# A transformer layer on eight cores: the order of the first transfers on SyncE's queue

## The chip, the cores and the metric

The kernel runs on all 8 cores of one Trainium2 chip, four on each of its two dies. Core c works on batch c // 2 and on every second row of it, and no data passes between cores. The time is that of the slowest core in device microseconds, the median of several runs.

## What is computed

One layer in float32: attention and then a feed-forward network, each with a residual and a layer norm behind it. The input has 4 batches of 512 rows of 256.

```python
q  = (x @ w_q + b_q).reshape(b, t, 16, 128)
kv = (x @ w_down + b_down) @ w_up + b_up           # latent of 64, then 4 k heads and 4 v heads
q, k = rmsnorm(q, qn_w), rmsnorm(k, kn_w)          # then rotary embedding (tables cos, sin)
s = q[head 0, :64] . k[head 0, :64], causal        # each row keeps its 64 best keys, and itself
scores = tanh(q . k / sqrt(128) / 30) * 30 + alibi + mask
y = softmax(scores) @ v;  y = y * sigmoid(y @ gate_w + gate_b)
x = layernorm(x + y @ w_o + b_o)
x = layernorm(x + gelu(x @ w1q.T + b1) @ w2q.T + b2)   # w1q, w2q ternary
```

## The kernel before

Every engine has its own stream, an order of calls written out by hand, and semaphores tie them. The work on q and k is cut into 13 units (`UNITS`): unit 0 is head 0 of q (`project(0)`), unit 1 is k group 0, units 2 and 3 are heads 1 to 3 of q for the two blocks of 128 own rows, and so on. For each unit TensorE projects into PSUM, ScalarE squares and sums (`measure`, L763), VectorE or GpSimd multiply by the tables (`rotated_cos` L423, `rotated_sin` L436) and add (`rotated_sum` L448), GpSimd takes the root (L1194, L1200), the unit is scaled (L456, or in ScalarE's copy, L777), TensorE turns it (L584) and ScalarE stores it (L786).

The first stretch, engine by engine, in the order of the streams:

- SyncE (SP, L465 to L490) issues x with w_down in two halves (L469), trig (L470), w_up (L471). It then waits until VectorE has split the biases into a high and a low part (`bias_split`) and for two sets of memsets, and issues four transfers that lay bias rows from SBUF into SBUF (L477, L478; 128 pieces of 64 or 32 bytes each). Then come wq's pieces 1 to 4 (L481), the constants (L483), bias rows of the layer, distances, gate_w, w_o and the residual rows. One queue serves all of them. Much later it loads w1 and w2 (L493, L494).
- ScalarE (L847 to L849) issues the small columns with the biases, the norm weights (broadcast to 128 partitions), and x of the own rows with wq's first piece, 384 KB. Its queue is another one; the 16 DMA engines are the same. Then it stores the latent (L857), makes the high part of w_up (L865), the lower operand of the latent (L860), and measures.
- TensorE (L737): 6 pairs of filler matmuls, `latent()` on x and w_down, 18 pairs of filler matmuls (`keep_busy`), `project(0)` (needs wq's first piece, and from L552 on the bias rows), `project(1)` (needs the latent's parts, w_up's high and low parts of its first 128 columns, and the bias rows in `wB`), `project(2)`, `project(3)`, and so on to the selection scores.
- VectorE (L1146): `bias_parts`, `signs` on the norm weights, five `table_rows` (L945: trig times norm weights), `latent_low` (L951), `up_high` (L957), two `table_rows`, `up_low` (L962), `up_low_rest` (L967), the last `table_rows`, then the products of unit 0 and of unit 1, the sum and the scaling of unit 1, and from L981 on the top-k selection (16 rounds for each of two blocks).
- GpSimd (L1221): memsets, mean square and root of unit 0, `rotated_sum(0)` (L448), `unit_scaled(0)`, mean squares and roots of units 1, 2 and 3.

The waits in front of a table, and the first wait for the bias rows:

```python
dve.wait_ge(nw_signed, 2)          # table_rows
dve.wait_ge(trig_loaded, 16)
...
if i == 0 and a == 0:              # project
    pe.wait_ge(brow_in, 32)
```

Of the kernel before, what the change touches and what calls it, by code (L numbers as in the profile page):

```python
# [28 lines left out]
KD = DIM // P  # L29
# [7 lines left out]
TQ = T // STRIDE  # L37
# [89 lines left out]
def layer_program(nc, x_down, x_wq, rows, w_up, w_o, gate_w, w1, w2, small, norm_w, table, dist, trig, out):  # L127
    with ExitStack() as ctx:  # L128
        def sb(name, shape, dt=F32):
            return ctx.enter_context(nc.sbuf_tensor(name, shape, dt))  # L130

        def sem(name):
            return ctx.enter_context(nc.semaphore(name))
# [4 lines left out]
        xwq = sb("x_queries_T_and_w_q", [P, KD * (TQ + NQ)])  # L138
        wup = sb("w_up_twice", [P, 2 * NK])
# [72 lines left out]
        trig_in = th_flat[:, 0:(NT + NQT) * HD].rearrange("p (c n h) -> p c n h", c=2, n=NT + NQT)  # L212
# [49 lines left out]
        wup_in = sem("wup_in")  # L262
# [4 lines left out]
        trig_loaded = sem("trig_loaded")  # L267
        nw_loaded = sem("nw_loaded")
        nw_signed = sem("nw_signed")
        wq_in = [sem(f"wq_in{i}") for i in range(5)]  # L270
# [189 lines left out]
        WQ_AT = [KD * HD * sum(WQ_HEADS[:i]) for i in range(6)]  # L460
# [4 lines left out]
        @block.sync  # L465
        def _(sp):
            for k in range(KD):
                at = slice(k * (T + P), (k + 1) * (T + P))
                sp.dma_start(xkd[:, at], x_down[:, at]).then_inc(xk_in[k], 16)  # L469
            sp.dma_start(trig_in.rearrange("p c n h -> p (c n h)"), trig).then_inc(trig_loaded, 16)  # L470
            sp.dma_start(wup[:], w_up).then_inc(wup_in, 16)  # L471

            sp.wait_ge(bias_split, 1)
            sp.wait_ge(setup_pool, 3)
            sp.wait_ge(setup_dve, 2)
            for part in range(2):
                sp.dma_start(brow_q[part:part + 1, :].bitcast(F32), bhl[:, part, 0:NQ // P].bitcast(F32)).then_inc(brow_in, 16)  # L477
                sp.dma_start(wB[LATENT + part:LATENT + part + 1, :].bitcast(F32), bhl[:, part, BC:].bitcast(F32)).then_inc(bup_in, 16)  # L478
            for i in range(1, 5):
                at = slice(KD * TQ + WQ_AT[i], KD * TQ + WQ_AT[i + 1])  # L480
                sp.dma_start(xwq[:, at], x_wq[:, at]).then_inc(wq_in[i], 16)  # L481
                if i == 1:
                    sp.dma_start(con[:, 0:C_OFFDIAG], table[:, 0:C_OFFDIAG]).then_inc(con_in, 16)  # L483
            for part in range(2):
                sp.dma_start(brow[part:part + 1, :].bitcast(F32), bhl[:, part, NQ // P:BC].bitcast(F32)).then_inc(layer_bias_in, 16)
            sp.dma_start(con[:, C_OFFDIAG:C_END], table[:, C_OFFDIAG:C_END]).then_inc(offdiag_in, 16)
            sp.dma_start(D[:], dist).then_inc(D_in, 16)
            sp.dma_start(gw[:], gate_w).then_inc(gw_in, 16)
            sp.dma_start(wo[:], w_o).then_inc(wo_in, 16)
            sp.dma_start(res[:], rows).then_inc(res_in, 16)  # L490

            sp.wait_ge(projected, NU)
            sp.dma_start(wraw[:, 0, :], w1).then_inc(w1_in, 16)  # L493
            sp.dma_start(wraw[:, 1, :], w2).then_inc(w2_in, 16)  # L494
            for j in range(NQT):
                sp.wait_ge(y_done[j], 1)
                sp.dma_start(out[P * j:P * (j + 1), :], y[:, j, :]).then_inc(y_out, 16)
            sp.wait_ge(y_out, 16 * NQT)
# [256 lines left out]
        def _(act):  # L755
# [90 lines left out]

            act.dma_start(cols[:], small).then_inc(cols_in, 16)  # L847
            act.dma_start(nw, norm_w.partition_broadcast(P)).then_inc(nw_loaded, 16)
            act.dma_start(xwq[:, 0:KD * TQ + WQ_AT[1]], x_wq[:, 0:KD * TQ + WQ_AT[1]]).then_inc(wq_in[0], 16)  # L849
            def halve_gate_bias():  # L850
                act.wait_ge(cols_in, 16)
                nc.scalar.mul(gb, gb, 0.5).then_inc(gb_halved, 1)
# [440 lines left out]
```

## Time and profile before

| | |
|---|---|
| median of 3 runs | 133.28 us (132.35 to 133.28) |
| the profiled execution | 131.79 us |
| its span, first to last instruction, slowest core (core 5) | 129.6 us |
| spans of the 8 cores | 126.4 to 129.6 us |
| busy on core 5 | TensorE 92%, its weight loads 77%, VectorE 70%, ScalarE 59%, GpSimd 48% |
| DMA, core 5 | 10.81 MB, mean 83 GB/s, nearly all of it in the first quarter |

A row of the timeline is: start in us, duration in us, engine, line, operation, output<-inputs, count, and in brackets the idle time of the engine just before it and what ended it. "SPq" and "ACTq" are the sequencers that issue a transfer; the duration there is that of the issue, not of the transfer. Line 503 is the helper that records every matmul. A row of busy times by stretch is: from and to in us, length, busy us (and count) of TensorE, its weight loads, VectorE, ScalarE and GpSimd, then TensorE's granted clock as a share of 2.4 GHz, the DMA engines' share and GB/s. A landing time is given as the least, the median and the greatest from issue to landing, in us.

### The profile page before, as it was taken

The page shows a single profiled execution, that of the slowest core. Times are in us where ns is not written, and L with a number is a line of the kernel's source. Part 1 is how long each engine was busy: PE and PEld are TensorE (multiplying, and loading weights), DVE is VectorE, ACT ScalarE, POOL GpSimd, SP SyncE. Part 2 cuts the span into 40 slices and gives each one's busy share as a digit, 9 for nine tenths or more (in the row PEclk, how much of TensorE's full clock was granted, in tenths as well). Part 3 has the DMA queues.
Part 4 walks back from the last instruction along what each step waited for, and adds up shares of the span by engine and source line. Part 5 has one row for each costly group of instructions (what it writes and reads, how often), then busy time and mean ns, then how long its engine had stood idle before and what let it go on. Part 6 is the DMA issues. An engine that isn't in the chain of part 4 may idle for free.

```text
span 129.6 us, 2343 instructions; the slowest of 8 cores (126.4 to 129.6 us)
## 1 busy us (share of the span) xinstructions
PE 118.9 (92%) x735; PEld 100.2 (77%) x735; DVE 91.3 (70%) x235; ACT 76.3 (59%) x226; POOL 62.5 (48%) x73
## 2 busy tenths in 40 slices
PE   6779999799899898999999999999999999989940
PEld 6229988358559376999998999999998898859930
DVE  5104848299999999998568668682995853469851
ACT  3102456858798748988798758755435732526401
POOL 8300048999999887594599533027114400030020
PEclk9999999999999999999999999999999999999995
DMA  3999999996000000990000000000000000000002
GB/s 49 227 230 296 328 292 282 318 313 235 5 3 0 0 5 0 273 336 38 0 8 3 0 0 0 5 0 0 0 0 0 5 0 0 0 0 5 0 0 81
DMA packets 3899, 10.81 MB, mean 83 GB/s; under 512 B 1328, under 2 KB 1840, under 8 KB 3376
## 3 DMA queue, kind: packets, MB, share of 16 engines
q1 hardware_dynamic: 3456, 9.99, 25.5%
q10 hardware_dynamic: 432, 0.68, 2.6%
q8 instruction: 6, 0.10, 0.3%
q14 instruction: 5, 0.04, 0.1%
HBM read 10.38 MB, written 0.26 MB: 82 GB/s over the span
## 4 chain that ended last, share of the span: by engine, by line
PE 47%; issue 10%; DVE 6%; POOL 4%; POOLq 1%; ACT 0%; DVEq 0%
PE psum L503 42%; PE psum L669 3%; PE psum L584 3%; DVE softcapped L1029 1%; POOL rotation_terms L436 1%; POOL rotated L448 1%; POOL rotation_terms L423 1%; POOL ln_rstd L1219 1%; DVE distance L1020 1%; DVE bn_stats L1101 1%; DVE rotation_terms L436 1%; POOLq L128 1%; DVE qT_hi_lo L1034 0%; DVE rotated L456 0%; DVE kT_hi_lo L1034 0%
## 5 line engine op out<-in xcount | busy, mean ns | idle before, releaser
L503 PE MATMUL psum<-V_and_twos,probs 128*128 128x129 f32 x192 | 24.3, 276 | 0.0
L503 PEld LDWEIGHTS psum<-V_and_twos,probs 128*128 128x128 f32 x192 | 22.9, 192 | 0.8 <-ACT probs L818 0.7
L448 POOL TENSOR_TENSOR rotated<-rotation_terms 128x512 f32<-128x512 f32 (+2 forms) x12 | 14.5, 1214 | 10.8 <-issue 7.6
L503 PE MATMUL psum<-w_o,y_gated 128*128 128x256 f32 x64 | 16.5, 382 | 0.0
L503 PE MATMUL psum<-x_queries_T_and_w_q 128*128 128x512 f32 (+2 forms) x40 | 15.7, 516 | 0.5 <-ACT unrotated L777 0.5
L763 ACT ACTIVATE squares<-psum 128x128 bf16<-128x128 f32 x48 | 12.7, 306 | 4.3 <-PE psum L503 4.3
L1200 POOL TENSOR_TENSOR rstd<-mean_squares,minus_half 128x4 f32<-128x4 f32 (+2 forms) x13 | 14.7, 1133 | 0.7
L1029 DVE SCALAR_TENSOR_TENSOR softcapped<-distance,softcapped 128x640 f32<-128x640 f32 x16 | 13.9, 882 | 1.5 <-ACT softcapped L809 1.5
L1214 POOL TENSOR_SCALAR rope_tables<-x_queries_T_and_w_q,w_half_scale 128x512 f32<-128x512 f32 x4 | 7.0, 1742 | 16.0 <-DVE w_half_scale L1048 11.8
L503 PEld LDWEIGHTS psum<-ones_square 128*128 128x128 f32 x80 | 12.9, 250 | 2.3 <-DVE ones_square L917 1.0
L503 PE MATMUL psum<-ones_square 128*128 128x128 f32 x80 | 13.1, 336 | 1.0 <-DVE ones_square L917 1.0
L818 ACT ACTIVATE probs<-softcapped 128x640 f32<-128x640 f32 x16 | 11.6, 738 | 2.3 <-DVE softcapped L1029 2.0
L503 PE MATMUL psum<-qT_hi_lo,kT_hi_lo 128*128 128x512 f32 (+3 forms) x72 | 12.8, 327 | 0.0
L503 PEld LDWEIGHTS psum<-w_o,y_gated 128*128 128x128 f32 x64 | 11.3, 190 | 1.4 <-DVE y_gated L1092 0.3
L503 PEld LDWEIGHTS psum<-qT_hi_lo,kT_hi_lo 128*128 128x128 f32 x72 | 11.3, 188 | 1.2 <-issue 0.2
L1219 POOL TENSOR_TENSOR ln_rstd<-ln_var,minus_half 128x2 f32<-128x2 f32 x2 | 1.8, 924 | 21.0 <-DVE ln_var L1109 21.0
L503 PEld LDWEIGHTS psum<-x_queries_T_and_w_q 128*128 128x128 f32 x40 | 6.7, 190 | 5.8 <-issue 3.1
L763 ACT ACTIVATION_READ_ACCUMULATOR squares<-psum 128x1 f32 x48 | 10.9, 237 | 0.0
L1194 POOL TENSOR_SCALAR mean_squares<-sum_squares 128x4 f32<-128x4 f32 (+2 forms) x13 | 3.1, 236 | 14.4 <-ACT squares L763 13.4
L503 PE MATMUL psum<-y_T,gate_w 128*128 128x256 f32 x32 | 9.8, 389 | 0.0
L996 DVE MATCH_REPLACE8 sel_work<-top,sel_work 128x256 f32<-128x256 f32 (+1 forms) x16 | 8.6, 543 | 0.0
L994 DVE MAX8 top<-sel_work 128x8 f32<-128x256 f32 (+1 forms) x16 | 8.4, 553 | 0.2
(114 smaller groups left out, 247.2 us busy)
## 6 DMA issues: line engine op xcount, KB each, us to landing
w_o<-in_w_o SPq DMA_DIRECT2D x1, 2048.0 KB, 18.2
x_queries_T_and_w_q<-in_w SPq DMA_DIRECT2D x2, 1024.0 KB, 8.6
x_queries_T_and_w_q<-in_x_wq SPq DMA_DIRECT2D x3, 512.0 KB, 8.9
gate_w<-in_gate_w SPq DMA_DIRECT2D x1, 1024.0 KB, 12.7
x_keys_T_and_w_down<-in_x_down SPq DMA_DIRECT2D x2, 320.0 KB, 5.3
w_up_twice<-in_w_up SPq DMA_DIRECT2D x1, 512.0 KB, 11.8
softcapped<-in_trig SPq DMA_DIRECT2D x1, 384.0 KB, 9.8
x_queries_T_and_w_q<-in_x_wq ACTq DMA_DIRECT2D x1, 384.0 KB, 10.9
```

What stands on the lines that cost most here:

```text
L448: ops.tensor_tensor(s, rot[:, i % 2, 0, 0:HD * n], rot[:, i % 2, 1, 0:HD * n], ALU.add).then_inc(added[i], 1)
L503: return pe.matmul(o, lhsT, rhs, start=start, stop=stop, skip_group_check=True)
L584: m = pe.transpose(o, qn[:, i % 2, HD * n:HD * (n + 1)], ident)
L669: m = pe.transpose(yT_ps[:, P * j:P * (j + 1)], yq[:, s % 2, j, :], ident)
L763: m = nc.scalar.activation(sq[:, i % 2, HD * n:HD * (n + 1)], unit_psum(i)[:, HD * n:HD * (n + 1)], ACT.Square, accum_out=ssq[:, i, n:n + 1])
L818: nc.scalar.activation(live(pr[:, s % 2, :]), halves(capped_head(s)), ACT.Exp, scale=SOFTCAP).then_inc(probs_done, 1)
L994: nc.vector.max(top8[:, j, :], v).then_inc(topk_link[j], 1)
L996: nc.vector.match_replace(v, top8[:, j, :], v, TAKEN).then_inc(topk_link[j], 1)
L1029: nc.vector.scalar_tensor_tensor(v, D[:].rearrange("p (k c) -> p k c", c=STEP), -slope(s) / SOFTCAP, v, ALU.mult, ALU.add).then_inc(biased ...
L1194: nc.gpsimd.tensor_scalar(msq[:, i, 0:n], ssq[:, i, 0:n], 1.0 / HD, RMS_EPS, ALU.mult, ALU.add).then_inc(msq_done, 1)
L1200: nc.gpsimd.tensor_tensor(rstd[:, i, 0:n], msq[:, i, 0:n], mhalf[:, 0:n], ALU.pow).then_inc(rstd_done, 1)
L1214: nc.gpsimd.tensor_scalar(below[:, 0, :], wraw[:, i, o], wscale[:, 2 + i:3 + i], None, ALU.is_lt).then_inc(compared, 1)
```

## The change

Three transfers change places. SP issues x of the own rows with wq's first piece as its third transfer, and ScalarE no longer does. trig and w_up leave their places ahead of SP's wait for the split biases; w_up is issued behind the four bias row transfers, trig behind w_up. Nothing else differs.

```diff
                 sp.dma_start(xkd[:, at], x_down[:, at]).then_inc(xk_in[k], 16)
-            sp.dma_start(trig_in.rearrange("p c n h -> p (c n h)"), trig).then_inc(trig_loaded, 16)
-            sp.dma_start(wup[:], w_up).then_inc(wup_in, 16)
-
+            sp.dma_start(xwq[:, 0:KD * TQ + WQ_AT[1]], x_wq[:, 0:KD * TQ + WQ_AT[1]]).then_inc(wq_in[0], 16)
             sp.wait_ge(bias_split, 1)
             sp.wait_ge(setup_pool, 3)
             sp.wait_ge(setup_dve, 2)
             for part in range(2):
                 sp.dma_start(brow_q[part:part + 1, :].bitcast(F32), bhl[:, part, 0:NQ // P].bitcast(F32)).then_inc(brow_in, 16)
                 sp.dma_start(wB[LATENT + part:LATENT + part + 1, :].bitcast(F32), bhl[:, part, BC:].bitcast(F32)).then_inc(bup_in, 16)
+            sp.dma_start(wup[:], w_up).then_inc(wup_in, 16)
+            sp.dma_start(trig_in.rearrange("p c n h -> p (c n h)"), trig).then_inc(trig_loaded, 16)
             for i in range(1, 5):
                 at = slice(KD * TQ + WQ_AT[i], KD * TQ + WQ_AT[i + 1])
                 sp.dma_start(xwq[:, at], x_wq[:, at]).then_inc(wq_in[i], 16)
...
             act.dma_start(nw, norm_w.partition_broadcast(P)).then_inc(nw_loaded, 16)
-            act.dma_start(xwq[:, 0:KD * TQ + WQ_AT[1]], x_wq[:, 0:KD * TQ + WQ_AT[1]]).then_inc(wq_in[0], 16)
```

## Rows read from the trace of the kernel before

**Rows 1.** Spans of the cores, with the mean granted clock.
```profile
core 0: 129.4 us, clock 0.982
...
core 5: 129.6 us, clock 0.988
core 6: 129.2 us, clock 0.979
core 7: 126.4 us, clock 0.993
```

**Rows 2.** Timeline, VectorE: start of the selection on cores 5, 6, 7.
```profile
25.22 0.42 DVE L981 TENSOR_TENSOR sel_work<-psum,constants 128x256 f32<-128x256 f32 x1 [2.90 <-PE psum L503]
...
24.81 0.42 DVE L981 TENSOR_TENSOR sel_work<-psum,constants 128x256 f32<-128x256 f32 x1 [2.90 <-PE psum L503]
...
22.02 0.43 DVE L981 TENSOR_TENSOR sel_work<-psum,constants 128x256 f32<-128x256 f32 x1 [2.90 <-PE psum L503]
```

**Rows 3.** Timeline, GpSimd: the sum of unit 0 on cores 5, 0, 6, 7.
```profile
18.70 0.73 POOL L448 TENSOR_TENSOR rotated<-rotation_terms 128x256 f32<-128x256 f32 x1
...
18.51 0.73 POOL L448 TENSOR_TENSOR rotated<-rotation_terms 128x256 f32<-128x256 f32 x1
...
18.28 0.73 POOL L448 TENSOR_TENSOR rotated<-rotation_terms 128x256 f32<-128x256 f32 x1
...
15.50 0.72 POOL L448 TENSOR_TENSOR rotated<-rotation_terms 128x256 f32<-128x256 f32 x1
```

**Rows 4.** Timeline, VectorE on core 6: tables to the products of unit 0.
```profile
12.86 1.23 DVE L945 TENSOR_TENSOR rope_tables<-softcapped,sel_work 128x256 f32<-128x256 f32 x5 [2.81 <-DMA softcapped<-in_trig]
...
14.91 0.23 DVE L957 CAST w_up_hi_hi<-w_up_twice 128x128 fp32r<-128x128 f32 x1
...
15.73 0.28 DVE L962 TENSOR_TENSOR w_up_lo_bias<-w_up_twice,w_up_hi_hi 64x128 fp32r<-64x128 f32 x1
...
17.78 0.41 DVE L423 TENSOR_TENSOR rotation_terms<-psum,rope_tables 128x256 f32<-128x256 f32 x1
```

**Rows 5.** Timeline, TensorE on core 6: wait for bias rows, first w_up matmul.
```profile
15.34 0.33 PE L503 MATMUL psum<-h_hi_lo,ones_r 128*128 128x128 f32 x1 [0.54 <-DMA h_hi_lo<-biases_hi_lo]
...
16.32 0.33 PE L503 MATMUL psum<-w_up_hi_hi,latent_T_hi_lo 128*128 128x128 f32 x1
```

**Rows 6.** Timeline, SP's queue on core 6: the issues.
```profile
1.63 0.42 SPq L470 DMA_DIRECT2D softcapped<-in_trig  x1
...
4.63 0.52 SPq L477 DMA_DIRECT2D h_hi_lo<-biases_hi_lo  x1
...
9.10 0.67 SPq L481 DMA_DIRECT2D x_queries_T_and_w_q<-in_x_wq  x1
```

**Rows 7.** Timeline, ScalarE: w_up's landing on cores 6, 0, 5.
```profile
14.79 0.95 ACT L865 ACTIVATE w_up_hi_hi<-w_up_twice 128x896 fp32r<-128x896 f32 x1 [4.55 <-DMA w_up_twice<-in_w_up]
...
14.82 0.95 ACT L865 ACTIVATE w_up_hi_hi<-w_up_twice 128x896 fp32r<-128x896 f32 x1 [3.01 <-DMA w_up_twice<-in_w_up]
...
13.90 0.95 ACT L865 ACTIVATE w_up_hi_hi<-w_up_twice 128x896 fp32r<-128x896 f32 x1 [3.38 <-DMA w_up_twice<-in_w_up]
```

**Rows 8.** Core 5: issue and landing time of w2; the page's row of out.
```profile
49.80 0.43 SPq L494 DMA_DIRECT2D x_queries_T_and_w_q<-in_w  x1
...
DMA to landing us min/median/max: 9.6/9.6/9.6
...
out<-rotation_terms SPq DMA_DIRECT2D x2, 128.0 KB, 1.8
```

**Rows 9.** Core 1: L448, L981, a stretch's busy times and clock; core 6's stretch.
```profile
16.13 0.72 POOL L448 TENSOR_TENSOR rotated<-rotation_terms 128x256 f32<-128x256 f32 x1
...
23.90 0.42 DVE L981 TENSOR_TENSOR sel_work<-psum,constants 128x256 f32<-128x256 f32 x1 [4.18 <-PE psum L503]
...
16.00:17.00 1.00, 1.00 (x3) 0.62 (x2) 0.43 (x3) 0.59 (x5) 0.83 (x3) 0.50 0.99 316
...
16.00:17.00 1.00, 0.90 (x9) 0.76 (x8) 1.00 (x3) 0.88 (x5) 0.00 (x0) 1.00 0.99 315
```

## The prediction

> **What bounds the kernel now.** I read the page first: TensorE is busy for most of the span, which invites the reading that only fewer matmuls would help. I then read the chain of work that ended last. It reaches back only to the middle of the span, so it says nothing of the first microseconds, where this change acts. The third view is the list of spans by core [rows 1]: the eight cores run the same instructions and differ by 3.2 us, core 7 at 126.4 and core 5 at 129.6 us. What differs between them is therefore the start. The timeline of VectorE gives the moment at which the top-k selection begins (L981, `store_selection(0, True)`): 25.22 us on core 5, 24.81 on core 6, 22.02 on core 7 [rows 2]. Taken from the spans, 104.4 us remain on each of the three. So nothing behind the selection's start absorbs a delay ahead of it: each us there is a us at the end, and core 7 shows it over 3 us.
>
> The next step back is GpSimd's `rotated_sum(0)` (L448): 18.70 us on core 5, 18.28 on core 6, 15.50 on core 7 [rows 3]. To L981 it is 6.52, 6.53 and 6.52 us. The code says why: GpSimd adds and scales unit 0, then takes the roots of units 1 and 2; ScalarE's copy of unit 2 waits for the last of these and stands ahead of the store of kT, which the selection scores need. So the question is when `rotated_sum(0)` can start. It needs the root of unit 0 and VectorE's three rotation products of unit 0.
>
> VectorE gets to these in a fixed order, and this is what the reader is to see in [rows 4], core 6. The first table of cosines waits for trig (L945, idle 2.81 us, released by the DMA) and starts at 12.86. Behind it in the same stream stand five tables (1.23 us), the low half of the latent (L951), the high half of w_up (L957), two tables, the low half of w_up (L962, 15.73 to 16.01), more of that, the last table, and the products of unit 0, which end at 17.78 + 0.41 = 18.19. No idle time stands before any of these. From trig's landing, then, L962 is done after 3.15 us and the products after 5.33 us, and GpSimd starts 0.09 us behind that. On core 6 trig has no slack at all. On core 5 the sum would start at 18.70 for any landing of trig up to 18.70 - 5.42 = 13.3.
>
> **The change, part by part.** No computation and no byte is added or removed; three transfers change places.
>
> (a) wq's first piece (384 KB) leaves ScalarE's queue and stands third on SP's. It lands earlier, as it no longer shares the way with trig. On core 6 the project(0) matmuls that need it run without a wait already, and only the next matmul waits, for the bias rows [rows 5]. Worth nothing by itself. ScalarE issues one DMA less, in front of a stretch in which it idles.
>
> (b) The four bias row transfers were issued behind trig and w_up (896 KB); now only behind wq's first piece. They land earlier. What waits for them is project(0) on core 6: 0.54 us before the matmul at 15.34 [rows 5]. That wait goes. But the stall moves: project(1) (16.32) needs w_up's low half from VectorE, and this comes 3.15 us after trig.
>
> (c) w_up and trig go behind the bias rows. These wait for the split biases, so SP issues the first only at 4.63 and is through with the four when it issues wq's second piece, at 9.10 on core 6 [rows 6]. w_up now takes that place, and trig the one behind. Trig was issued at 1.63: over 7 us later. Everything further on SP's queue (wq's other pieces, the constants and so on) is issued some 0.9 us later, two issues of 0.42 us and their gaps [rows 6]; their users come late enough that I cost it at nothing: project(2) has TensorE's queue of project(1) in front of it, which is late itself, and the constants are first used by the identity behind two products of unit 1. If that cover were gone, it would cost those 0.9 us.
>
> **When does trig land?** No row shows it; I bound it in two ways, on core 6. First by issue: w1 and w2, 2048 KB on a queue with nothing in front, land 9.6 us after w2's issue; a lone 128 KB transfer takes 1.8 us, so 7.8 us are left for the bytes, 262 GB/s [rows 8]. For 896 KB that is 3.4 + 1.8 = 5.2 us, from 9.10: 14.3. Second by work: before, the slowest DMA engine was through with x, the norm weights, trig, wq's first piece and w_up when w_up landed, 14.79 [rows 7]. The same bytes now stand ahead of trig's landing, only with trig last. So 14.8 if the queue never runs dry. Both must hold, so I take the later, 14.8. Below it: if the bias issues take only their first one's 0.52 us each, w_up goes at 6.8 and trig lands at 12.0 by the first count: no loss. Above it: the queue runs dry for a whole fixed 1.8 us: 16.6.
>
> At 14.8 the sum of unit 0 starts at 14.8 + 5.42 = 20.2 instead of 18.28 on core 6, 1.9 us later: 129.2 + 1.9 = 131.1. Core 0: 14.8 on the same ground [rows 7], 20.2 against 18.51 [rows 3]: 129.4 + 1.7 = 131.1. Core 5: 13.9, 19.3 against 18.70: 129.6 + 0.6 = 130.2. So the slowest core ends at 131.1, 1.5 us above its 129.6. The profiled execution took 131.79, 2.2 us around its span: it would be 133.3. It lies below all three timed runs (132.35 to 133.28, median 133.28); the same 1.5 us on their median gives 134.8.
>
> The Trainium skill, "DMA: Bandwidth & Descriptors", section "Rules for kernel authors", says to issue a DMA early and wait late, since its fixed cost then overlaps. It speaks against part (c), as the rows do. Its section "Anatomy of one DMA" has about 2.0 us plus bytes at 436 GB/s for GpSimd's path: 4.1 us for 896 KB, an estimate by which trig would land at 13.2 on core 6 and the time would stay near 133.3. The rows here show 262 GB/s with all eight cores loading, so the trace does not bear that rate out.
>
> **The rivals.**
>
> *The clock falls as well.* Without the rows' wait TensorE would be through with project(0) before 16.32 - 0.54 = 15.8 on core 6 and wait for 14.8 + 3.15 = 17.95. On core 1, where it waited like this, the granted clock stood at 0.50, the lower level of 1.2 GHz, at 16 to 17 us, and from L448 to L981 it took 7.77 us and not 6.52 [rows 9]: 1.25 us more. Against it: core 6 waited 0.54 us too [rows 5], and its row of the same stretch has 1.00 [rows 9]. If it falls on a slow core: 134.8 + 1.25 = 136.1.
>
> *Trig is hidden anyway.* If it lands by 13.2 on the slow cores, the loss on core 6 is 13.2 + 5.42 - 18.28 = 0.3 us, under core 5's span: 133.3. For it: SP's first bias issue took 0.52 us, but all four 4.47 us [rows 6]; with less in the queue ahead of them they may go faster. Against it: the bytes.
>
> *Faster.* One mechanism: the bias rows' wait before project(0). It is worth 0.54 us on core 6, and 1.25 more where the clock falls behind it, as on core 1. If it is such a core that makes 133.28 out of 131.79, the time falls to about 131.8. It decides only if trig lands before 12.86 - 0.54 = 12.3 on core 6, as otherwise VectorE is late in its place. In the profiled execution it would give nothing, as core 5 ends last and does not wait there.
>
> *The change does nothing*, as neither the rows nor trig are on a path: that is excluded on core 6, where the idle time before both is in the rows [rows 4, 5], and lies in the hidden case otherwise.
>
> **How the numbers follow.** Forecast without the fall of the clock: 0.5, 133.9 to 135.8 (trig between 14.0 and 15.8 on core 6). With the fall: 0.17, around 136.1. Hidden: 0.27, 133.0 to 133.8. Faster: 0.06, 131.8. The latest landing, 16.6, gives 22.0 - 18.28 = 3.7 us on core 6, 132.9, 3.3 above 129.6: 136.6. This is the upper end; the lower one is 133.2, inside the hidden case, as leaving out a part of it and the faster one makes some 0.15, and a small part stands above. One per cent, 1.3 us, is about what a measurement tells from no change. The forecast's 1.5 lies just above that bound: of its 0.5 I put 0.38 above, and with the fall 0.17, so slower 0.55; same 0.12 + 0.27 = 0.39; faster 0.06.
>
> **What would show it.** Right: on the slow cores VectorE's idle time before the first L945 ends at 14 to 15.5 and is put down to trig; L957 follows with no wait for w_up; TensorE idles before the first w_up matmul; no wait for the bias rows is left; L981 starts 1 to 2 us later and 104.4 us before the end. Wrong: trig lands before 13.3; or the start moves and the end does not; or the latent, which needs only x, comes earlier than before because ScalarE's queue carries less, which would shift all of this forward.

## The result: slower, by at least twice the forecast loss

The changed kernel takes 136.39 us (median of four runs, 136.14 to 136.44) against 133.28 before. By these medians it loses 3.1 us, or 2.3%; the ratio on record, which compares the executions themselves, is 1.0279, 95% interval 1.0224 to 1.0335, and ratios are what the experiments below are measured by. Executions in which one die ran longer at a lower clock are left out of every ratio. The profiled execution took 136.44 us against 131.79 of the one before. Behind the changed lines the line numbers are lower by one: L945, L951, L957, L962 and L981 of before are L944, L950, L956, L961 and L980.

Spans of the cores, with the mean granted clock, against [rows 1]:

```profile
core 0: 133.0 us, clock 0.971
core 1: 133.3 us, clock 0.987
core 2: 132.8 us, clock 0.986
core 3: 132.1 us, clock 0.974
core 4: 131.1 us, clock 0.994
core 5: 134.1 us, clock 0.964
core 6: 130.7 us, clock 0.995
core 7: 134.5 us, clock 0.962
```

Core 7, the fastest of [rows 1] at 126.4 us, is now the last. Only cores 4 and 6 end at or under the forecast 131.1.

The timeline of VectorE on core 7 answers to [rows 4] and [rows 2] (start and duration in us; in brackets the idle time before it and what ended it), with GpSimd's sum of unit 0 as in [rows 3]:

```profile
16.50 1.23 DVE L944 TENSOR_TENSOR rope_tables<-softcapped,sel_work 128x256 f32<-128x256 f32 x5 [7.70 <-DMA softcapped<-in_trig]
...
18.55 0.23 DVE L956 CAST w_up_hi_hi<-w_up_twice 128x128 fp32r<-128x128 f32 x1
...
19.36 0.28 DVE L961 TENSOR_TENSOR w_up_lo_bias<-w_up_twice,w_up_hi_hi 64x128 fp32r<-64x128 f32 x1
...
30.42 0.42 DVE L980 TENSOR_TENSOR sel_work<-psum,constants 128x256 f32<-128x256 f32 x1 [4.54 <-PE psum L503]
...
21.91 0.72 POOL L448 TENSOR_TENSOR rotated<-rotation_terms 128x256 f32<-128x256 f32 x1 [3.82 <-DVE rotation_terms L423]
```

VectorE waits 7.70 us for trig, then runs the same stream in the same time: low half of w_up done 3.14 us after trig (3.15 before), GpSimd's sum 5.41 us after it (5.42 before). But from L448 to L980 it is 8.51 us and not 6.52. Behind the selection nothing changed: 134.5 - 30.42 = 104.1 us to the end. The same on core 6, where trig landed early and that stretch kept its length (26.33 - 19.81 = 6.52 us; 130.7 - 26.33 = 104.4):

```profile
14.40 1.23 DVE L944 TENSOR_TENSOR rope_tables<-softcapped,sel_work 128x256 f32<-128x256 f32 x5 [5.76 <-DMA softcapped<-in_trig]
...
26.33 0.42 DVE L980 TENSOR_TENSOR sel_work<-psum,constants 128x256 f32<-128x256 f32 x1 [2.90 <-PE psum L503]
```

The chain that ended last, which before reached back only to the middle of the span, now begins at the start and leads through trig (start, duration, what; shorter pieces left out):

```profile
0.73 3.79 DMA bias_columns<-in_small
5.52 1.25 SPq L476
6.81 1.47 SPq L475
9.58 6.82 DMA softcapped<-in_trig
...
19.79 7.69 PE psum L503 x26
```

The bias columns land, SP issues the four rows, trig is issued at 9.58 and lands 6.82 us later. SP's queue on core 7, against [rows 6]:

```profile
4.97 0.51 SPq L475 DMA_DIRECT2D h_hi_lo<-biases_hi_lo  x1
5.52 1.25 SPq L476 DMA_DIRECT2D w_up_lo_bias<-biases_hi_lo  x1
6.81 1.47 SPq L475 DMA_DIRECT2D h_hi_lo<-biases_hi_lo  x1
8.33 0.59 SPq L476 DMA_DIRECT2D w_up_lo_bias<-biases_hi_lo  x1
8.96 0.57 SPq L477 DMA_DIRECT2D w_up_twice<-in_w_up  x1
9.58 0.43 SPq L478 DMA_DIRECT2D softcapped<-in_trig  x1
```

From the first row to w_up it is 3.99 us, little less than the 4.47 that core 6 took before. Over the eight cores the same distance is 2.6 to 4.0 us now and was 2.5 to 4.5 before: with less in the queue ahead of them the issues went hardly faster.

**What the queue did meanwhile.** Busy times by stretch on core 7 (columns: stretch, length, TensorE's busy time and matmuls, granted clock, busy share of the 16 DMA engines, GB/s):

```profile
9.00:10.00 1.00, 1.00 (x4) 0.50 0.14 10
10.00:11.00 1.00, 1.00 (x6) 0.50 0.81 33
11.00:12.00 1.00, 1.00 (x8) 0.62 0.34 29
12.00:13.00 1.00, 1.00 (x12) 1.00 0.69 221
...
18.00:19.00 1.00, 0.00 (x0) 0.79 0.96 299
19.00:20.00 1.00, 0.21 (x1) 0.50 0.95 336
```

For three microseconds, 9 to 12, the core's DMA engines moved 10 to 33 GB/s, on core 6 of before 261 to 336. The DMA view of that window says what they moved, for core 7 of after and for core 6 of before:

```profile
DMA packets 271, 0.07 MB, mean 24 GB/s; under 512 B 256, under 2 KB 256, under 8 KB 271
```

```profile
DMA packets 431, 0.87 MB, mean 290 GB/s; under 512 B 177, under 2 KB 177, under 8 KB 431
```

In both windows packets under 512 bytes go by, 256 and 177. By their size I take them for the bias rows, 4 to 8 KB a transfer. Before, large packets ran beside them. Now hardly any did. The four rows of core 7 landed 4.6, 4.4, 3.8 and 2.5 us after their issue, the last at 10.8. The Trainium skill, "DMA: Bandwidth & Descriptors", section "Rules for kernel authors", says that a transfer under 64 KB is mostly overhead and that many small ones should be joined into one. The trace agrees: 0.07 MB in three microseconds here.

It is not shown that the rows' packets held the engines up. w_up's bytes came only from about 12 us on, 3 us after its issue and over 1 us after the last row had landed. A load that is issued with nothing in front of it needs most of that time too. This is w1 on core 5 of before, its issue and then the stretches behind it (columns as above):

```profile
49.43 0.33 SPq L493 DMA_DIRECT2D x_queries_T_and_w_q<-in_w  x1
...
51.00:52.00 1.00, 0.56 (x5) 1.00 0.25 57
52.00:53.00 1.00, 1.00 (x11) 1.00 0.88 319
```

In stretches of a quarter of a microsecond its first bytes show at 51.75, 2.3 us after the issue. So the larger part of the gap on core 7 is this: between 1.63 and 8.96 us SP issued nothing large, as it waited for the biases and then issued the rows, and w_up's first bytes then took 3 us to come, where w1's took 2.3. The gap also differs by core. In stretches of one microsecond from 8 to 12 us the engines moved less than 100 GB/s four times on core 5, three times on cores 2 and 7, twice on 0, 1 and 6, once on 3 and 4.

**What TensorE did.** It waits for w_up's low half, which comes behind trig on VectorE. Its first matmul on w_up, cores 7, 2 and 4:

```profile
19.79 0.45 PE L503 MATMUL psum<-w_up_hi_hi,latent_T_hi_lo 128*128 128x128 f32 x1 [3.93 <-DVE w_up_lo_bias L961]
```

```profile
19.24 0.30 PE L503 MATMUL psum<-w_up_hi_hi,latent_T_hi_lo 128*128 128x128 f32 x1 [2.73 <-DVE w_up_lo_bias L961]
```

```profile
18.14 0.30 PE L503 MATMUL psum<-w_up_hi_hi,latent_T_hi_lo 128*128 128x128 f32 x1 [1.38 <-DVE w_up_lo_bias L961]
```

This one wait sorts the cores. After 0.98 us (core 6) and 1.38 (core 4) the granted clock stayed at 1.00 and L448 to L980 took 6.52 and 6.53 us. After 2.73 us (core 2), 2.90 (1), 3.93 (7), 4.09 (3), 5.04 (0) and 5.50 (5) it fell to 0.50, the level of 1.2 GHz, and the stretch took 7.44, 7.45, 8.51, 8.37, 7.83 and 8.88 us: 0.9 to 2.4 us more. This is the loss seen on core 1 in [rows 9], now on six cores.

### The profile page after: what moved, and what is told of

Read it like the earlier page. It is cut to its first block, busy times and chain, and to the rows that moved or that the text cites. A ratio compares the mean times of both kernels' runs of the same rounds, so it can differ in the third digit from the quotient of the medians.

```text
span 134.5 us, 2343 instructions; the slowest of 8 cores (130.7 to 134.5 us)
## 1 busy us (share of the span) xinstructions
PE 119.6 (89%) x735; PEld 101.0 (75%) x735; DVE 90.7 (67%) x235; ACT 76.2 (57%) x226; POOL 62.5 (47%) x73
## 4 chain that ended last, share of the span: by engine, by line
PE 53%; DVE 20%; issue 11%; DMA 8%; SPq 3%; ACT 1%; POOL 1%; POOLq 1%; DVEq 0%
PE psum L503 47%; DVE sel_work L995 7%; DVE top L993 6%; DMA softcapped<-in_trig 5%; PE psum L584 3%; DMA bias_columns<-in_small 3%; PE psum L669 3%; SPq L475 1%; SPq L476 1%; DVE softcapped L1028 1%; POOL ln_rstd L1218 1%; DVE rope_tables L944 1%; DVE bn_stats L1100 1%; DVE sel_work L980 1%; DVE latent_T_hi_lo L950 1%
## 5 line engine op out<-in xcount | busy, mean ns | idle before, releaser
L448 POOL TENSOR_TENSOR rotated<-rotation_terms 128x512 f32<-128x512 f32 (+2 forms) x12 | 14.5, 1215 | 14.6 <-issue 7.6
L763 ACT ACTIVATE squares<-psum 128x128 bf16<-128x128 f32 x48 | 12.7, 297 | 9.4 <-PE psum L503 9.4
L503 PE MATMUL psum<-x_queries_T_and_w_q 128*128 128x512 f32 (+2 forms) x40 | 17.5, 566 | 0.1
L503 PE MATMUL psum<-w_o,y_gated 128*128 128x256 f32 x64 | 16.5, 382 | 0.0
L1028 DVE SCALAR_TENSOR_TENSOR softcapped<-distance,softcapped 128x640 f32<-128x640 f32 x16 | 13.9, 883 | 1.5 <-ACT softcapped L809 1.5
L503 PEld LDWEIGHTS psum<-ones_square 128*128 128x128 f32 x80 | 11.9, 233 | 2.1 <-DVE ones_square L916 1.0
L503 PE MATMUL psum<-ones_square 128*128 128x128 f32 x80 | 12.1, 318 | 1.0 <-DVE ones_square L916 1.0
L503 PE MATMUL psum<-qT_hi_lo,kT_hi_lo 128*128 128x512 f32 (+3 forms) x72 | 12.9, 328 | 0.0
L503 PEld LDWEIGHTS psum<-x_queries_T_and_w_q 128*128 128x128 f32 x40 | 7.7, 215 | 6.1 <-issue 4.3
L763 ACT ACTIVATION_READ_ACCUMULATOR squares<-psum 128x1 f32 x48 | 10.8, 229 | 0.0
L1193 POOL TENSOR_SCALAR mean_squares<-sum_squares 128x4 f32<-128x4 f32 (+2 forms) x13 | 3.2, 245 | 15.2 <-ACT squares L763 14.4
L503 PE MATMUL psum<-w_up_hi_hi,latent_T_hi_lo 128*128 128x128 f32 (+1 forms) x20 | 6.4, 342 | 3.9 <-DVE w_up_lo_bias L961 3.9
## 6 DMA issues: line engine op xcount, KB each, us to landing
gate_w<-in_gate_w SPq DMA_DIRECT2D x1, 1024.0 KB, 12.6
```

The costliest lines, as they stand in the source:

```text
L448: ops.tensor_tensor(s, rot[:, i % 2, 0, 0:HD * n], rot[:, i % 2, 1, 0:HD * n], ALU.add).then_inc(added[i], 1)
L503: return pe.matmul(o, lhsT, rhs, start=start, stop=stop, skip_group_check=True)
L763: m = nc.scalar.activation(sq[:, i % 2, HD * n:HD * (n + 1)], unit_psum(i)[:, HD * n:HD * (n + 1)], ACT.Square, accum_out=ssq[:, i, n:n + 1])
L1028: nc.vector.scalar_tensor_tensor(v, D[:].rearrange("p (k c) -> p k c", c=STEP), -slope(s) / SOFTCAP, v, ALU.mult, ALU.add).then_inc(biased ...
L1193: nc.gpsimd.tensor_scalar(msq[:, i, 0:n], ssq[:, i, 0:n], 1.0 / HD, RMS_EPS, ALU.mult, ALU.add).then_inc(msq_done, 1)
```

## The experiments

Each ratio is to the kernel before, timed beside it on the same chip. Theory: the loss is part (c), trig behind the four rows; the landing costs one part, and TensorE's clock, which falls in the wait, another. Rivals: part (a); w_up's place; SP's wait for the biases by itself; and the chain through trig without a clock.

**The parts alone.** `wq_piece_alone` is the kernel before with part (a) only:

```diff
+            sp.dma_start(xwq[:, 0:KD * TQ + WQ_AT[1]], x_wq[:, 0:KD * TQ + WQ_AT[1]]).then_inc(wq_in[0], 16)
             sp.dma_start(trig_in.rearrange("p c n h -> p (c n h)"), trig).then_inc(trig_loaded, 16)
...
-            act.dma_start(xwq[:, 0:KD * TQ + WQ_AT[1]], x_wq[:, 0:KD * TQ + WQ_AT[1]]).then_inc(wq_in[0], 16)
```

> Part (a) alone: wq's first piece third on SP's queue, trig and w_up behind it and ahead of the wait, as before. My theory (only the place of trig and w_up behind the bias rows costs) expects trig to land no more than about 1 us later than before and the time within 1% of 133.3 us (ratio 0.99 to 1.01). A rival (moving wq's piece off ScalarE's queue costs by itself, as one queue is slower than two) expects 1.5% or more of the loss of 2.8%.

Measured: 132.6 us, ratio 1.0019 (0.9978 to 1.0061). Part (a) is worth nothing by itself that these runs can tell, as the prediction had it.

`behind_rows_alone` is the kernel before with w_up and trig behind the four rows, wq's first piece still on ScalarE's queue:

```diff
-            sp.dma_start(trig_in.rearrange("p c n h -> p (c n h)"), trig).then_inc(trig_loaded, 16)
-            sp.dma_start(wup[:], w_up).then_inc(wup_in, 16)
...
+            sp.dma_start(wup[:], w_up).then_inc(wup_in, 16)
+            sp.dma_start(trig_in.rearrange("p c n h -> p (c n h)"), trig).then_inc(trig_loaded, 16)
             for i in range(1, 5):
```

> Part (c) alone: w_up and trig behind the four bias row transfers, wq's first piece stays on ScalarE's queue. My theory expects nearly the whole loss: ratio 1.02 to 1.03, SP's queue near dry (under 100 GB/s) at some time between 9 and 12 us, the first table at 14.5 to 16.5 us. The rival that wq's piece carries the loss expects a ratio under 1.01.

Measured: 135.4 us, ratio 1.0252 (1.0171 to 1.0332), nearly the whole loss. The tables start at 13.4 to 15.5 us. The near dry queue that was expected shows on cores 1, 2, 5 and 6 only. On cores 0, 3, 4 and 7 no stretch of one microsecond from 8 to 13 us is under 130 GB/s, and yet core 3 ends at 132.7 us, against 133.0 of the last. So a late core does not need a dry queue: the late issue and the wait behind it were enough there. Core 3's wait, and its selection 8.93 us behind a sum that started at 19.48:

```profile
17.36 0.44 PE L502 MATMUL psum<-w_up_hi_hi,latent_T_hi_lo 128*128 128x128 f32 x1 [2.56 <-DVE w_up_lo_bias L961]
...
28.41 0.42 DVE L980 TENSOR_TENSOR sel_work<-psum,constants 128x256 f32<-128x256 f32 x1 [4.96 <-PE psum L502]
```

**Which of the two transfers.** `trig_in_front` is the changed kernel with trig back ahead of the wait, w_up still behind the rows:

```diff
             sp.dma_start(xwq[:, 0:KD * TQ + WQ_AT[1]], x_wq[:, 0:KD * TQ + WQ_AT[1]]).then_inc(wq_in[0], 16)
+            sp.dma_start(trig_in.rearrange("p c n h -> p (c n h)"), trig).then_inc(trig_loaded, 16)
             sp.wait_ge(bias_split, 1)
...
-            sp.dma_start(trig_in.rearrange("p c n h -> p (c n h)"), trig).then_inc(trig_loaded, 16)
```

> The changed kernel, with trig put back in front of SP's wait; only w_up stays behind the bias rows. Trig should land by 11 to 12 us. Theory one (the stream of VectorE is held by trig) expects the first table at 11 to 12, then a wait for w_up: w_up has 512 KB to move after an issue near 8.8, so 12.5 to 14 us, and the low part of w_up is done 1.2 us after that, at 14 to 15.3: TensorE hardly waits, ratio 0.99 to 1.005. A rival (anything behind the rows costs the same, as the queue runs dry either way) expects 1.015 to 1.03.

Measured: 132.6 us, ratio 1.0006 (0.9965 to 1.0046). The whole loss is gone. On core 5 the tables are done early and VectorE waits for w_up behind them, which the kernel can bear:

```profile
12.01 1.23 DVE L944 TENSOR_TENSOR rope_tables<-softcapped,sel_work 128x256 f32<-128x256 f32 x5 [2.83 <-DMA softcapped<-in_trig]
15.32 0.23 DVE L956 CAST w_up_hi_hi<-w_up_twice 128x128 fp32r<-128x128 f32 x1 [1.29 <-DMA w_up_twice<-in_w_up]
...
25.20 0.43 DVE L980 TENSOR_TENSOR sel_work<-psum,constants 128x256 f32<-128x256 f32 x1 [2.90 <-PE psum L503]
```

The selection starts at 25.20, as on core 5 before (25.22). The clock fell on core 2 alone, which still ends at 128.6 us.

`w_up_in_front` is the mirror image: w_up back ahead of the wait, only trig behind the rows.

```diff
             sp.dma_start(xwq[:, 0:KD * TQ + WQ_AT[1]], x_wq[:, 0:KD * TQ + WQ_AT[1]]).then_inc(wq_in[0], 16)
+            sp.dma_start(wup[:], w_up).then_inc(wup_in, 16)
             sp.wait_ge(bias_split, 1)
...
-            sp.dma_start(wup[:], w_up).then_inc(wup_in, 16)
```

> The changed kernel, with w_up put back in front of SP's wait and only trig behind the rows: the mirror of the run with trig in front, which was as fast as before (ratio 1.0006). If trig's place alone carries the loss, as it stands at the head of VectorE's stream, trig is issued at about 8.5 and lands at 12.5 to 14.5 (384 KB and not 896 KB behind the issue), and the ratio is 1.005 to 1.018. If what counts is only how many bytes stand behind the rows, this is as fast as before, within 0.5%.

Measured: 135.35 us, ratio 1.0193 (1.0139 to 1.0248), just above what was expected. w_up landed at 10.7 to 13.6 us and was still on its way when trig was issued. Trig alone behind the rows, 384 KB, lets the tables start at 12.7 to 15.3 us. The slowest core shows both parts of the loss:

```profile
14.49 1.23 DVE L944 TENSOR_TENSOR rope_tables<-softcapped,sel_work 128x256 f32<-128x256 f32 x5 [5.45 <-DMA softcapped<-in_trig]
...
28.97 0.42 DVE L980 TENSOR_TENSOR sel_work<-psum,constants 128x256 f32<-128x256 f32 x1 [5.10 <-PE psum L503]
...
17.78 0.45 PE L503 MATMUL psum<-w_up_hi_hi,latent_T_hi_lo 128*128 128x128 f32 x1 [2.29 <-DVE w_up_lo_bias L961]
```

**The wait or the rows.** `ahead_of_rows` keeps w_up and trig behind SP's wait for the biases, but ahead of the four rows:

```diff
             sp.wait_ge(setup_dve, 2)
+            sp.dma_start(wup[:], w_up).then_inc(wup_in, 16)
+            sp.dma_start(trig_in.rearrange("p c n h -> p (c n h)"), trig).then_inc(trig_loaded, 16)
             for part in range(2):
...
-            sp.dma_start(wup[:], w_up).then_inc(wup_in, 16)
-            sp.dma_start(trig_in.rearrange("p c n h -> p (c n h)"), trig).then_inc(trig_loaded, 16)
```

> The changed kernel, with w_up and trig issued behind the wait for the split biases but ahead of the four bias row transfers. It parts the wait (until about 5 us) from the rows' own issues (another 3.3 us). Theory one (the queue runs dry because SP spends until 8.2 to 9.0 us on the rows) expects w_up issued at about 5, the queue never under 100 GB/s behind 8 us, the first table at 12 to 13.5, the bias rows landing at 13.5 to 15 and a ratio of 1.00 to 1.012. If any place behind the wait is too late, the ratio is 1.02 or more.

Measured: 133.45 us, ratio 1.0048 (1.0012 to 1.0085). Trig is issued at 5.0 to 6.1 us instead of 8.3 to 9.6, the tables start at 13.1 to 14.4, and the DMA engines of core 5 never drop below 161 GB/s from 8 to 13 us. So of 2.8% the wait carries some 0.5% and standing behind the rows the rest. That rest has two parts which no run separates: the 2.6 to 4.0 us that SP spends on issuing the rows, and whatever their packets cost the loads behind them.

`two_rows_between` issues w_up and trig behind two of the four rows:

```diff
+            sp.dma_start(brow_q[0:1, :].bitcast(F32), bhl[:, 0, 0:NQ // P].bitcast(F32)).then_inc(brow_in, 16)
+            sp.dma_start(wB[LATENT:LATENT + 1, :].bitcast(F32), bhl[:, 0, BC:].bitcast(F32)).then_inc(bup_in, 16)
             sp.dma_start(wup[:], w_up).then_inc(wup_in, 16)
             sp.dma_start(trig_in.rearrange("p c n h -> p (c n h)"), trig).then_inc(trig_loaded, 16)
+            sp.dma_start(brow_q[1:2, :].bitcast(F32), bhl[:, 1, 0:NQ // P].bitcast(F32)).then_inc(brow_in, 16)
+            sp.dma_start(wB[LATENT + 1:LATENT + 2, :].bitcast(F32), bhl[:, 1, BC:].bitcast(F32)).then_inc(bup_in, 16)
```

> The changed kernel with w_up and trig issued after two of the four bias rows instead of after all four. With trig ahead of the rows (but behind the wait) the ratio was 1.005, behind all four 1.028. If each row's issue and its slow transfer delays trig by its own share, trig lands about halfway, 14.0 to 15.5, TensorE waits 1 to 3 us ahead of the first w_up matmul on about half of the cores, and the ratio is 1.010 to 1.022. If it is one threshold (whether anything large is behind the rows at all), it is either 1.00 to 1.008 or 1.024 and up.

Measured: 133.83 and 133.76 us, against a median of 132.53 before: about 1.0095, with no interval, just under the 1.010 to 1.022 expected from a share per row and above the 1.008 of one threshold. It stands between `ahead_of_rows` and the change, but not by trig's landing: the tables start at 13.1 to 14.1 us, no later than in `ahead_of_rows` and mostly ahead of the 14.0 to 15.5 expected. So it does not show that each row delays trig by a share. What it adds is waits of TensorE: on cores 3, 5 and 7 for the rows left behind, then for w_up's low half, and the clock falls on four cores. Core 7:

```profile
14.22 0.33 PE L504 MATMUL psum<-h_hi_lo,ones_r 128*128 128x128 f32 x1 [2.10 <-DMA h_hi_lo<-biases_hi_lo]
...
17.38 0.44 PE L504 MATMUL psum<-w_up_hi_hi,latent_T_hi_lo 128*128 128x128 f32 x1 [2.27 <-DVE w_up_lo_bias L962]
```

The orders together, by the time at which trig is issued; "slow stretches" counts the cores on which it took over 7 us from the sum of unit 0 to the selection, and on each of them the clock had fallen to 0.50:

| kernel | trig issued, us | tables start, us | slow stretches | ratio |
|---|---|---|---|---|
| before | 1.6 | 9.4 to 12.9 | 1 | |
| wq_piece_alone | 2.1 | 10.3 to 13.5 | 0 | 1.0019 |
| trig_in_front | 2.1 | 9.9 to 12.6 | 1 | 1.0006 |
| ahead_of_rows | 5.0 to 6.1 | 13.1 to 14.4 | 2 | 1.0048 |
| two_rows_between | 6.5 to 7.5 | 13.1 to 14.1 | 4 | about 1.0095 |
| w_up_in_front | 7.6 to 10.0 | 12.7 to 15.3 | 1 | 1.0193 |
| behind_rows_alone | 7.7 to 8.4 | 13.4 to 15.5 | 5 | 1.0252 |
| the change | 8.3 to 9.6 | 14.2 to 16.5 | 6 | 1.0279 |

The issues, the start of the tables and the count are those of one execution of each kernel, the ratios those of several.

**The clock by itself.** `filler_10` is the changed kernel with ten pairs of filler matmuls more, at the place where TensorE waits anyway. They shorten the idle time and move no transfer.

```diff
-project(0); project(1); project(2)
+project(0); keep_busy(10); project(1); project(2)
```

> The changed kernel with ten more pairs of filler matmuls (2.3 us at the upper clock) between project(0) and project(1), where TensorE waited 1 to 5.5 us. Transfers and VectorE are as in the changed kernel. If the fall of the clock to its lower level is a separate part of the loss (1.0 us on cores 1 and 2, 1.3 to 2.4 us on 0, 3, 5 and 7), the cores whose tables come latest keep the upper clock or fall for half as long, and the ratio comes down from 1.028 to 1.012 to 1.022, though cores that waited only 1 us lose 1.3 us. If the clock costs nothing by itself, the ratio stays at 1.028 or rises.

Measured: 135.02 us, ratio 1.016 (1.0083 to 1.0236). The interval just meets that of the change, so the timing alone doesn't settle it; the trace of core 7 does. Trig lands as late as in the change (16.51 against 16.50 us), the sum of unit 0 starts at 21.92 against 21.91, and the rest of the difference is the clock:

```profile
19.80 0.30 PE L503 MATMUL psum<-w_up_hi_hi,latent_T_hi_lo 128*128 128x128 f32 x1 [1.81 <-DVE w_up_lo_bias L961]
...
28.45 0.42 DVE L980 TENSOR_TENSOR sel_work<-psum,constants 128x256 f32<-128x256 f32 x1 [2.90 <-PE psum L503]
```

```profile
19.00:20.00 1.00, 0.20 (x2) 1.00 1.02 295
20.00:21.00 1.00, 1.00 (x9) 1.00 0.93 283
```

With 1.81 us of idle time instead of 3.93 the clock stays at 1.00, the selection starts 6.53 us behind the sum and not 8.51, and the core ends at 132.8 instead of 134.5. From 16 us on the clock stayed up on all cores but core 3. On this core the fall is therefore a cost of its own, 1.7 us. By the ratios it would be some 1.2 of the 2.8%, and the landing the rest; as the intervals overlap, that split is not shown.

**The chain through trig.** `up_parts_first` is the changed kernel with VectorE's stream turned round, so that w_up's parts, which TensorE waits for, stand ahead of all eight tables (the lines that these replace are left out):

```diff
+            latent_low(); up_high(); up_low(); up_low_rest()
+            table_rows(ROW_COS, 0); table_rows(ROW_COS, 1); table_rows(ROW_SIN, 0); table_rows(ROW_SIN, 1)
+            table_rows(KEY_COS, 0); table_rows(KEY_COS, 1); table_rows(KEY_SIN, 0); table_rows(KEY_SIN, 1)
```

> The changed kernel, with VectorE's order changed: the latent's low half and the parts of w_up ahead of all eight tables. w_up lands 1 to 2 us ahead of trig, so project(1) can start some 0.7 us behind w_up and not 3.2 us behind trig. If TensorE's wait before project(1), and the fall of its clock behind it, carry the second half of the loss, the ratio comes down to 1.005 to 1.018. If all of the loss is trig's landing time and the tables themselves, as they gate the products of unit 0, it stays at 1.02 to 1.028.

Measured: 135.08 us, ratio 1.0175 (1.0074 to 1.0276). It recovers a part at most, as its interval overlaps that of the change. w_up is there at 12.3 to 14.8 us, and the sum of unit 0 starts at 18.3 to 20.0 instead of 19.6 to 21.9. A part of the gain is given back. The stretch from there to the selection is 7.0 to 7.9 us on all cores but core 1. On core 6 TensorE, which is now ahead, waits 0.51 us before it turns unit 0 and 0.99 us before the selection scores, and the clock falls at 24 us,

```profile
24.81 2.92 PE L503 MATMUL psum<-kT,qT 64*128 64x256 f32 x4 [0.99 <-ACT kT L786]
```

```profile
24.00:25.00 1.00, 0.19 (x1) 0.87 0.99 352
25.00:26.00 1.00, 1.00 (x3) 0.50 1.14 336
```

and the core ends 106.7 us behind the selection's start (132.8 - 26.07) instead of 104.4.

**Three tries at a version that beats both.** `rows_on_act` takes the rows off SP's way: the kernel before with wq's piece on SP's queue, and ScalarE issuing the four rows, with the same waits. The added rows of ScalarE's stream (what SP loses is left out):

```diff
+            act.wait_ge(bias_split, 1)
+            act.wait_ge(setup_pool, 3)
+            act.wait_ge(setup_dve, 2)
+            for part in range(2):
+                act.dma_start(brow_q[part:part + 1, :].bitcast(F32), bhl[:, part, 0:NQ // P].bitcast(F32)).then_inc(brow_in, 16)
+                act.dma_start(wB[LATENT + part:LATENT + part + 1, :].bitcast(F32), bhl[:, part, BC:].bitcast(F32)).then_inc(bup_in, 16)
             halve_gate_bias(); store_latent(0);
```

> A version meant to be better than both: from the kernel before, wq's first piece goes to SP's queue, ahead of trig and w_up, and ScalarE issues the four bias row transfers (with the same waits) on its own queue behind the norm weights. The rows then need not pass 896 KB. Expected: rows land at 8 to 10 us and no core waits for them, trig and w_up land as before. As the slowest cores are bound by x's second half and the filler matmuls, not by the rows, the ratio is 0.99 to 1.002; if ScalarE is late for the latent because of the four issues, 1.005.

Measured: 134.78 us, ratio 1.0137 (1.0093 to 1.0181), a miss. The rows are issued at 4.63 to 6.78 us on core 5, yet land 8.8 and 9.5 us later (medians of two), and TensorE waits for them:

```profile
15.42 0.33 PE L500 MATMUL psum<-h_hi_lo,ones_r 128*128 128x128 f32 x1 [3.07 <-DMA h_hi_lo<-biases_hi_lo]
```

In the changed kernel on core 5 they land 2.7 and 2.4 us after issue, with x and wq's first piece issued ahead of them and w_up and trig behind. So a second queue brings them no way of their own past the large transfers. The Trainium skill, "DMA: Bandwidth & Descriptors", section "Rules for kernel authors", says that spreading transfers over the issuing engines only saves issue time, as all run on the same 16 DMA engines. The trace agrees.

`latent_ones_first` is the kernel before with ScalarE's copy of the latent, which needs no w_up, ahead of its copy of w_up:

```diff
-halve_gate_bias(); store_latent(0); up_high(); store_latent(1); measure(0)
+halve_gate_bias(); store_latent(0); store_latent(1); up_high(); measure(0)
```

> The kernel before with one swap on ScalarE: the copy latB (store_latent(1), which needs no w_up) stands ahead of the copy wA of w_up instead of behind it. If ScalarE's queue order makes the latent copies wait for w_up and TensorE for them, the copy is done by about 12.5 instead of 15 to 16.5 and nothing else changes in time: VectorE's chain over the tables ends later anyway on most cores. Expected ratio 0.993 to 1.003, below 0.993 only if that copy was last on the core that sets the end.

Measured: 132.46 us, ratio 1.0009 (0.9976 to 1.0042). On core 5 the copy is done at 10.8 us, ahead of w_up's landing at 14.3, and the time does not move: the copy was not what the last core waited for.

`ones_first_filler` adds the ten pairs of filler matmuls to that:

> The same swap and ten filler matmuls more between project(0) and project(1), so that TensorE has no pause over about 0.5 us before the first w_up matmul. If the fall of the granted clock to 0.50 after a pause costs the kernel before too (it fell on core 1 in its profile, where the stretch from the first rotated_sum to the selection took 7.8 us instead of 6.5), the clock stays at 1.00 on all cores at 18 to 24 us and the ratio is 0.985 to 0.998. If the filler only delays project(1), it is 1.00 to 1.01.

Measured: 133.87 us, ratio 1.0107 (1.007 to 1.0145). The gain hoped for, 0.985 to 0.998, did not come. What helped behind a late trig hurts where trig is early. TensorE is not waiting there, so the filler delays real work: on core 0 the granted clock is 1.00 in each stretch read between 16 and 25 us, yet from L448 (19.40) to L981 (27.57) it takes 8.17 us instead of 6.52, and 8.1 to 8.2 on every other core.

None of the eleven kernels beats the one before.

## Why the prediction was wrong in size, step by step

Two steps failed: trig's landing was put too early on most cores, and the fall of TensorE's clock, which came on six cores, was left out of the main sum.

**Right: the path.** Nothing behind the selection's start absorbs a delay: 104.0 to 104.4 us remain on all eight cores, against 104.4 in [rows 1, 2]. VectorE's stream moves with trig as a block (3.15 and 5.42 us, measured 3.14 and 5.41). Part (a) is worth nothing (`wq_piece_alone`). In part (b) the wait for the bias rows [rows 5] is gone from TensorE's timeline, and the stall moved to the first w_up matmul. w_up's own place costs nothing (`trig_in_front`). L956 has no wait for it in the change.

**Wrong: trig's landing, taken as 14.8 "if the queue never runs dry".** That condition failed. The work-count argument needs bytes in the queue at all times, and each core had one to four microseconds at less than 100 GB/s. On core 6, for which 14.8 was worked out, the tables start at 14.40: near, with a condition that did not hold, so by luck. On core 0 they start at 15.55 against 14.8, on core 5 at 15.76 against 13.9, and on core 7, for which nothing was forecast, at 16.50. The other estimate, by issue, had w_up at 9.10 and 5.2 us from there to trig's landing. The issue term was fair, 8.96 on core 7, but trig landed 16.40 - 8.96 = 7.4 us later, 2.2 us more. Of these, 1.2 us stand before the first bytes: 3.0 us and not the 1.8 taken from a lone 128 KB transfer [rows 8], though w1's 2.3 us to its first bytes could have been read on core 5. The other 1.0 us is the moving: 4.4 us and not 3.4. In these 4.4 us the engines moved 1.2 MB, 0.3 more than w_up and trig have, so bytes of later transfers went along. From w_up's issue to the start of the tables it is 6.0 to 8.0 us over the cores, and it does not follow the dry time: 7.3 us on core 4 with one dry microsecond, 6.2 on core 6 with two. The case of a dry queue was priced, at 16.6, and used only as the upper end of the range; that core 7 came to 16.50 is near it by chance, as the gap there was 3 us and not the 1.8 behind the 16.6.

**Wrong: the fall of the clock as a rival at 0.17.** The prediction worked out an idle time of 17.95 - 15.8 = 2.15 us on core 6 and set against it a wait of 0.54 us that had cost no clock, a quarter as long. The trace of before had a better measure on core 1, whose clock fell after a wait half as long as the one worked out:

```profile
13.34 0.33 PE L503 MATMUL psum<-h_hi_lo,ones_r 128*128 128x128 f32 x1 [1.11 <-DMA h_hi_lo<-biases_hi_lo]
```

With trig later still the waits were 2.7 to 5.5 us on six cores, and all six fell. Its price was low too: 1.25 us from one core [rows 9], measured 0.9 to 2.4.

**The sum again, with the measured terms, for core 7.** The forecast for a slow core was 131.1. Trig at 16.50 instead of 14.8 adds 1.7 us, the clock 8.51 - 6.52 = 2.0 us: 134.8, against a span of 134.5. Two terms, each mis-sized the same way and the second fed by the first, make the profiled difference 136.44 - 131.79 = 4.65 us instead of 1.5; on the medians it is 3.1, as the profiled execution of before was faster than its three timed runs.

**The choice of cores.** The forecast was made for cores 0, 5 and 6, the slow ones of before. The last core of after is 7, where trig had been among the first to land (9.51 us). In the other executions of the changed kernel the last is core 5, cores 3 and 5 together, and core 7 again. A change that replaces the slowest transfer also redraws which core is last, so the price is that of the worst core in the new order.

**What stays open.** How long an idle time the clock bears is not settled. In the change 1.38 us kept it and 2.73 us did not, but over all runs there is no clean bound: core 1 of before lost it after 1.11 us, in `ahead_of_rows` core 7 lost it after 1.60 us, in `w_up_in_front` core 4 kept it after 2.83 us, by the 6.52 us from its sum to its selection. Why trig lands 2.3 us apart on different cores of one run is open too. So is what lengthens some row issues from 0.5 to 1.5 us, and how the loss behind the rows divides between SP's issuing time and the rows' own packets.

## What to carry to other kernels

Before moving a large load behind a semaphore wait and small transfers, add up when it can be issued at all: here the wait and four small issues took SP to 7.5 to 9.0 us, and the first bytes came 2 to 3.5 us after that. An estimate by bytes and bandwidth needs something large in the queue at every moment; check that first. Where a load's delay ends in an idle TensorE, price the fall of its clock in the main forecast once the idle time is longer than a wait behind which the clock was seen to fall, on any core.

## What the runs showed that was not expected

- On core 7 the DMA engines moved 10 to 33 GB/s for three microseconds, though w_up had been issued at the start of them. A load issued into an empty queue, w1 on core 5 of before, showed its first bytes 2.3 us after its issue too.
- Four transfers of 4 to 8 KB took 2.5 to 4.6 us each to land on core 7, with nothing large beside them at the end.
- Ten pairs of filler matmuls gained 1.7 us on core 7 where TensorE was waiting and cost 1.65 us (8.17 - 6.52) on core 0 where it was not.
- On core 5 the rows issued on ScalarE's queue from 4.63 us on landed 8.8 and 9.5 us later (medians of two); issued by SP in the changed kernel, ahead of w_up and trig, 2.7 and 2.4 us later.
